# A two-stage convolution block with routed experts: logit transposes, half signals, sigmoid and token comparison moved

### What is the reference?

```python
# x: (1, 512, 512, 128) float32
def _L0_conv_ref(x, ...):                       # on _ln_c(x)
    a = sigmoid((x @ Wa1 + ba1) * (x @ Wa2 + ba2))          # 16 channels
    b = sigmoid((x @ Wb1 + bb1) * (x @ Wb2 + bb2))
    g = sigmoid(x @ Wg + bg)
    z = einsum('bikc,bkjc->bijc', a, b)
    return g * (_ln(z, ln2_g, ln2_b) @ Wz + bz)

def _L0_ffn_ref(x, gate_w, gate_b, weight1, weight2):       # on _ln_t(tokens), 64 experts, K = 8
    logits = einsum('bsd,ed->bse', x, gate_w) + gate_b
    probs = softmax(logits, axis=1)                         # over the tokens
    topv, topi = top_k(probs, K) of each expert
    pooled = sum over k of x[topi] * topv
    h = gelu(concat(pooled, 1) @ weight1)                   # each expert has its own weights
    out = concat(h, 1) @ weight2
    return zeros.at[topi].add(out * topv)                   # equal tokens add up

x = x + _L0_conv_ref(_ln_c(x), ...)
t = tokens(x)
t = t + _L0_ffn_ref(_ln_t(t), ...)
```

### What was edited?

Four things are moved; no arithmetic is added or taken away.

- In the second stage TensorE transposes the logits of a group one step later (group n - 4 in step n instead of n - 3), and behind the eight transposes of y instead of at the end of the step.
- GpSimd's addition of the first half of a group signals on a new semaphore, `y_low`. TensorE's first four transposes and VectorE's first four statistics wait for it, and the last four for `y_ready`, after the second half.
- In the first stage ScalarE's sigmoid runs three groups behind instead of two.
- In the tail the comparison of tokens on VectorE and TensorE moves behind the first expert layer, and GpSimd clears `hidden4` and `pooled1` before the gather of the places instead of behind the gather of the rows.

```diff
@@ -272,6 +272,7 @@
         h_psum = sem("h_psum")
         gated_low = sem("gated_low")
         gated = sem("gated")
+        y_low = sem("y_low")
         y_ready = sem("y_ready")
         y_psum = sem("y_psum")
         yt_ready = sem("yt_ready")
@@ -586,7 +587,7 @@
                         pool.wait_ge(xg_loaded[s], (r * (U2 // NX) + u // NX + 1) * 16)
                         pool.wait_ge(gated_low, n + 1)
                         pool.sem_inc(pool_gate, 1)
-                        G.tensor_tensor(yg[:, s, 0:HT], yg[:, s, 0:HT], xg[:, s, 0:HT], ALU.add)
+                        G.tensor_tensor(yg[:, s, 0:HT], yg[:, s, 0:HT], xg[:, s, 0:HT], ALU.add).then_inc(y_low, 1)
                         pool.wait_ge(gated, n + 1)
                         G.tensor_tensor(yg[:, s, HT:GT], yg[:, s, HT:GT], xg[:, s, HT:GT], ALU.add).then_inc(y_ready, 1)
                     for back in (3, 1) if u % ZB == 1 else ():
@@ -611,6 +612,10 @@
             G.affine_select(out=before, in_=before, compare_op=ALU.is_gt, fill=0.0,
                             base=0, pattern=[[1, P]], channel_multiplier=-1).then_inc(tail_pool, 1)
 
+            G.memset(hidden4, 0.0).then_inc(cleared, 1)
+            for v in range(NX):
+                pool.wait_ge(y_stored[v], NG // NX * 16)
+            G.memset(pooled1, 0.0).then_inc(cleared, 1)
             pool.wait_ge(cell_ready, 1)
             for k in range(K):
                 pool.indirect_dma_start(out=place_got[:, k:k + 1], out_offset=None, in_=place_cells,
@@ -622,8 +627,6 @@
                 pool.indirect_dma_start(out=rows[:, k], out_offset=None, in_=out_rows,
                                         in_offset=bass.IndirectOffsetOnAxis(ap=tok_u[:, k:k + 1], axis=0)
                                         ).then_inc(rows_in, 16)
-            G.memset(pooled1, 0.0).then_inc(cleared, 1)
-            G.memset(hidden4, 0.0).then_inc(cleared, 1)
 
             pool.wait_ge(final_ready, 1)
             for k in range(K // 2):
@@ -668,10 +671,10 @@
                             act.wait_ge(xt_psum, 2 * n + half + 1)
                             since(act, proj_ready, 2 * (n - 1) + half + 1)
                             A.activation(xT1[:, half], psum[:, half, :], ACT.Copy, bias=1.0).then_inc(xt_ready, 1)
-                    m, v = n - 2, (u - 2) % U1
+                    m, v = n - 3, (u - 3) % U1
                     if valid(m):
                         act.wait_ge(prod_ready, m + 1)
-                        rm = chunk_of(r, u, 2)
+                        rm = chunk_of(r, u, 3)
                         act.wait_ge(at_psum, 4 * rm + 4)
                         act.sem_inc(act_gate, 1)
                         blk, g = group_at(m)
@@ -1034,7 +1037,7 @@
                                 last.then_inc(ybn_done, 1)
 
                     if bn:
-                        dve.wait_ge(y_ready, n + 1)
+                        dve.wait_ge(y_low, n + 1)
                     if u == 2:
                         finish(0)
                     if u == 3:
@@ -1057,6 +1060,8 @@
                     chain(5)
                     if u == 3:
                         finish(9)
+                    if bn:
+                        dve.wait_ge(y_ready, n + 1)
                     stats(4)
                     chain(6)
                     if u == 2:
@@ -1200,20 +1205,6 @@
             V.tensor_copy(tok_u, got[:, 0])
             V.drain().then_inc(tok_ready, 1)
 
-            for k in range(K // 2):
-                V.tensor_scalar(diag[:, k], ident[:, :], got[:, 0, k:k + 1], None, ALU.mult)
-            V.drain().then_inc(diag_ready, 1)
-            dve.wait_ge(tok_row_psum, 1)
-            V.tensor_copy(tok_row, psum[:, 0, :].rearrange("p (k q) -> p k q", q=P))
-            V.drain()
-            for s in range(K // 2):
-                for t in range(K // 2):
-                    V.tensor_scalar(same[:, s, t], tok_row[:, t], got[:, 0, s:s + 1], None, ALU.is_equal)
-            V.drain()
-            for t in range(K // 2):
-                V.tensor_tensor(same_before[:, t], same[:, t, t], before, ALU.mult)
-            V.drain().then_inc(same_ready, 1)
-
             dve.wait_ge(rows_in, 16 * K // 2)
             for k in range(K // 2):
                 V.bn_stats(st3[:, k], rows[:, k])
@@ -1232,12 +1223,6 @@
             V.tensor_copy(pooled1[:, :, bass.ds(0, 32, 33)], psum[:, 1, 0:E].rearrange("p (j e) -> p j e", j=2))
             V.drain().then_inc(pooled_ready, 1)
 
-            dve.wait_ge(count_psum, 1)
-            V.tensor_scalar(tok_wf, psum[:, 5, 0:K // 2], 1.0, float(2 * N * N), ALU.min, ALU.mult)
-            V.drain()
-            V.tensor_tensor(tok_wf, tok_wf, got[:, 0], ALU.add)
-            V.drain()
-            V.tensor_copy(tok_w, tok_wf)
             dve.wait_ge(h1_done, EC)
             dve.wait_ge(last_in, 64)
             V.tensor_tensor(hpre, w1_last, psum[:, 3, :], ALU.add)
@@ -1257,6 +1242,26 @@
                 V.tensor_copy(hidden4[:, :, :, bass.ds(16 * 33 * half, 16, 33)],
                               ht[:, :, half, :, 16 * half:16 * (half + 1)])
             V.drain().then_inc(ht_ready, 1)
+            for k in range(K // 2):
+                V.tensor_scalar(diag[:, k], ident[:, :], got[:, 0, k:k + 1], None, ALU.mult)
+            V.drain().then_inc(diag_ready, 1)
+            dve.wait_ge(tok_row_psum, 1)
+            V.tensor_copy(tok_row, psum[:, 0, :].rearrange("p (k q) -> p k q", q=P))
+            V.drain()
+            for s in range(K // 2):
+                for t in range(K // 2):
+                    V.tensor_scalar(same[:, s, t], tok_row[:, t], got[:, 0, s:s + 1], None, ALU.is_equal)
+            V.drain()
+            for t in range(K // 2):
+                V.tensor_tensor(same_before[:, t], same[:, t, t], before, ALU.mult)
+            V.drain().then_inc(same_ready, 1)
+
+            dve.wait_ge(count_psum, 1)
+            V.tensor_scalar(tok_wf, psum[:, 5, 0:K // 2], 1.0, float(2 * N * N), ALU.min, ALU.mult)
+            V.drain()
+            V.tensor_tensor(tok_wf, tok_wf, got[:, 0], ALU.add)
+            V.drain()
+            V.tensor_copy(tok_w, tok_wf)
             dve.wait_ge(o_psum, 1)
             V.tensor_copy(o_sb, psum[:, 4, 0:CZ])
             V.drain().then_inc(ot_ready, 1)
@@ -1365,11 +1370,21 @@
                     n = r * U2 + u
                     m, v = n - 1, (u - 1) % U2
                     if valid(m):
-                        pe.wait_ge(y_ready, m + 1)
+                        pe.wait_ge(y_low, m + 1)
                         since(pe, yt_ready, m)
                         for t in range(GT):
+                            if t == HT:
+                                pe.wait_ge(y_ready, m + 1)
                             last = PE.transpose(psum[:, 2 + t // HT, t % HT * P:(t % HT + 1) * P], yg[:, v % NX, t], ident[:, :])
                         last.then_inc(y_psum, 1)
+                    m = n - 4
+                    if valid(m):
+                        pe.wait_ge(logit_ready, m + 1)
+                        since(pe, exp_done, m)
+                        for g in range(HT):
+                            last = PE.transpose(psum[:, 6, g * P:(g + 1) * P],
+                                                logit[:, 2 * g:2 * g + 2, :].rearrange("p t e -> p (t e)"), ident[:, :])
+                        last.then_inc(lt_psum, 1)
                     m, v = n - 2, (u - 2) % U2
                     if valid(m):
                         pe.wait_ge(yt_ready, m + 1)
@@ -1399,32 +1414,10 @@
                         if before:
                             pe.wait_ge(z_ready, before[0] + 1)
                         turn_zn(7)
-                    m = n - 3
-                    if valid(m):
-                        pe.wait_ge(logit_ready, m + 1)
-                        since(pe, exp_done, m)
-                        for g in range(HT):
-                            last = PE.transpose(psum[:, 6, g * P:(g + 1) * P],
-                                                logit[:, 2 * g:2 * g + 2, :].rearrange("p t e -> p (t e)"), ident[:, :])
-                        last.then_inc(lt_psum, 1)
-
             phase2(pe, body2)
 
             pe.drain()
             pe.sem_inc(ends, 1)
-            pe.wait_ge(diag_ready, 1)
-            pe.wait_ge(tail_pool, 5)
-            for k in range(K // 2):
-                last = PE.matmul(psum[:, 0, k * P:(k + 1) * P], ones_m, diag[:, k], start=True, stop=True)
-            last.then_inc(tok_row_psum, 1)
-
-            pe.wait_ge(same_ready, 1)
-            for t in range(K // 2):
-                for s in range(t + 1):
-                    last = PE.matmul(psum[:, 5, t:t + 1], same[:, s, t] if s < t else same_before[:, t],
-                                     ones_m[:, 0:1], start=(s == 0), stop=(s == t))
-            last.then_inc(count_psum, 1)
-
             pe.wait_ge(rows_ready, 1)
             for k in range(K // 2):
```

(13 more changed lines are left out.)

### Where does the old version spend its time?

The page is one execution under the profiler, slowest core; times in us unless marked ns, Lnnn a source line. Parts: engine busy times, 40 slices in busy tenths (PEclk is TensorE's granted clock), DMA queues, the critical chain, the costliest instruction groups (busy, mean ns, idle before and its releaser), DMA issues. The chain is left out here.

```text
span 2907.3 us, 73777 instructions
## 1 busy us (share of the span) xinstructions
PE 2459.2 (85%) x16595; PEld 2059.6 (71%) x16595; DVE 2511.9 (86%) x9891; ACT 1338.0 (46%) x3008; POOL 1836.7 (63%) x2714
## 2 busy tenths in 40 slices
PE   5999999999999977888888888888888888877716
PEld 4888888888888865776767766666767777666514
DVE  6999999999999952999899998899999999999950
ACT  3877777777777751333333333333333333333300
POOL 5988888888888854665566655555556656555420
PEclk9999999999999988999999999999999999899957
DMA  5988888888888854887778877778878878799806
GB/s 169 286 278 279 275 276 276 274 279 277 274 280 278 276 205 132 292 291 264 271 272 271 283 269 253 256 262 275 276 262 282 283 267 283 253 328 335 301 25 236
DMA packets 276382, 763.57 MB, mean 263 GB/s; under 512 B 45594, under 2 KB 78812, under 8 KB 275932
## 3 DMA queue, kind: packets, MB, share of 16 engines
q1 hardware_dynamic: 246988, 740.20, 75.8%
q10 hardware_dynamic: 28560, 19.35, 2.3%
q0 software_dynamic: 512, 0.53, 0.1%
HBM read 472.00 MB, written 287.97 MB: 261 GB/s over the span
## 5 line engine op out<-in xcount | busy, mean ns | idle before, releaser
L523 POOL TENSOR_SCALAR arena<-arena 128x128 f32<-128x128 f32 x1792 | 859.7, 493 | 198.1 <-DVE arena L826 198.1
L1307 PE MATMUL psum<-w_all,arena 128*128 128x192 f32 x4096 | 910.2, 328 | 0.1
L589 POOL TENSOR_TENSOR arena<-arena 128x512 f32<-128x512 f32 x256 | 326.1, 1274 | 614.3 <-DVE arena L997 405.9
L721 ACT ACTIVATE arena<-psum 128x1024 f32<-128x1024 f32 x256 | 262.0, 1023 | 856.2 <-PE psum L1378 846.5
L1307 PEld LDWEIGHTS psum<-w_all,arena 128*128 128x128 f32 x4096 | 627.8, 194 | 39.2 <-ACT arena L670 0.4
L1304 PE MATMUL psum<-ident,arena 128*128 128x128 f32 x2048 | 566.8, 277 | 80.3 <-ACT arena L670 57.7
L1032 DVE BATCH_NORM_STATS2 arena<-arena 128x6 f32<-128x128 f32 x2048 | 504.4, 282 | 31.8 <-POOL arena L591 27.6
L853 DVE BATCH_NORM_STATS2 arena<-arena 128x6 f32<-128x128 f32 x2048 | 506.5, 279 | 0.4 <-issue 0.3
L1378 PE MATMUL psum<-w_exp,arena 128*128 128x64 f32 x4096 | 501.1, 277 | 0.0
L1378 PEld LDWEIGHTS psum<-w_exp,arena 128*128 128x128 f32 x4096 | 495.0, 198 | 0.0
L1304 PEld LDWEIGHTS psum<-ident,arena 128*128 128x128 f32 x2048 | 288.6, 141 | 132.3 <-issue 122.0
(11 more groups left out here) (186 smaller groups left out, 3273.9 us busy)
## 6 DMA issues: line engine op xcount, KB each, us to landing
arena<-in_x_dram SPq DMA_DIRECT2D x512, 512.0 KB, 5.0
gate_dram<-arena SPq DMA_DIRECT2D x256, 512.0 KB, 5.3
arena<-gate_dram SPq DMA_DIRECT2D x256, 512.0 KB, 5.8
out_dram<-arena SPq DMA_DIRECT2D x256, 512.0 KB, 3.2
arena<-aT_dram SPq DMA_DIRECT2D x128, 256.0 KB, 5.3
aT_dram<-arena SPq DMA_DIRECT2D x64, 256.0 KB, 2.6
b_flat<-in_L_ffn_weight_dram ACTq DMA_DIRECT2D x64, 256.0 KB, 5.5
b_flat<-in_L_ffn_weight_dram SPq DMA_DIRECT2D x32, 512.0 KB, 11.0
```

The source lines that it names most:

```text
L523: norm = G.tensor_scalar(x_in[:, s, t], x_in[:, s, t], norm1[:, par, 0, i + t:i + t + 1], norm1[:, par, 1, i + t:i + t + 1], ALU.mult, ALU ...
L589: G.tensor_tensor(yg[:, s, 0:HT], yg[:, s, 0:HT], xg[:, s, 0:HT], ALU.add)
L1307: pr = PE.matmul(psum[:, 2 + 2 * half + t // 2, at:at + 4 * C + CZ], xT1[:, half, t * P:(t + 1) * P], w_all[:, :], start=True, stop=True)
```

### How fast was the old version?

| what | value |
|---|---|
| median of 3 runs | 2919.0 us (2917.62 to 2920.76) |
| the profiled execution's own time | 2909.01 us |
| its span | 2907.3 us |
| landing of the gather of places, a piece of the chain of waits | 2.39 us |

### Did it help?

Run time went down by 1.0%.

| what | before | after |
|---|---|---|
| median | 2918.3 us (2916.8 to 2920.8, 4 runs) | 2888.6 us (2884.9 to 2890.6, 4 runs) |
| the profiled execution's own time | 2909.0 us | 2890.6 us |
| its span | 2907.3 us | 2888.9 us |
| z starts (VectorE's first copy of z) | 1097.77 us | 1107.88 us |
| the last group's first gate multiplication (L997 before, L1000 after) starts | 2750.24 us | 2742.68 us |

The ratio of after to before is 0.9896 with a 95% interval of 0.9879 to 0.9913: the change makes the kernel about 30 us faster. By the last three rows of the table the second stage became 17.7 us shorter (1652.5 to 1634.8 us), the stretch from the candidate load to the end 10.5 us shorter (131.85 to 121.33 us), and the first stage ended 10 us later.

What follows compares the result with a forecast made beforehand. The prediction took VectorE to pace the first and second stages, and the comparison to head the tail's chain. From 2919 us it took 25 (second stage), 7 (tail) and 0 (first stage): 2887 us, range 2862 to 2912.

Steps and rivals of the forecast that it cites:

- The statistics start one addition earlier: Second stage: the signal after GpSimd's first half addition returns about 20 us of VectorE's 27.6 us wait.
- TensorE no longer stands at the logit transposes, so z comes earlier: Second stage: TensorE skips waiting for ScalarE's exp, returning perhaps 12 of 41.1 us idle at VectorE's z subtraction.
- Max waits for the later transposes: Second stage: max reads logit transposes now behind eight y transposes and may wait; 7 us charged.
- The first stage gains nothing, since VectorE paces it: First stage: ScalarE waits 179.7 us for VectorE's product, but VectorE sets the pace, so 0 us gained.
- VectorE waiting at the product for the later sigmoid: First stage, part of the slower case (chance 0.10): about 0.1 us lost in each of 256 groups.
- The prediction's sum for that loss: Whole kernel, slower case (chance 0.10): first-stage product waits, plus max waits eating the second stage's gain, give about 2930 us.
- The tail: Tail: row statistics begin 10 us earlier, clearings meeting the candidate search cost perhaps 3 us; 7 us less.

### Why was the prediction right, and where its terms were not?

The main cause: in the second stage VectorE sets the pace, and it stood for 27.6 us at the statistics for GpSimd's second addition. With that wait moved behind the first four statistics, on VectorE alone, the kernel took 2890.1 instead of 2914.9 us. That is 24.9 us, against 29.7 us of the full change (2918.3 to 2888.6 us). Most of the rest is the tail, whose change alone brought 10.3 us; the later sigmoid took back about 4 us.

The prediction was 2887 us. That it came within 2 us of the measured 2888.6 us is in part luck: measured alone, two of the parts gained 2.5 and 3.3 us more than was forecast, and the two others 2.4 and 4.0 us less.

- *The statistics start one addition earlier: 20 us.* Right. The wait for GpSimd fell from 27.6 to 4.5 us, and with the signal after the first half addition alone, for VectorE and TensorE, the kernel was 22.5 us faster.
- *TensorE no longer stands at the logit transposes, so z comes earlier: 12 of the 41.1 us of the z subtraction.* This step failed. The later transposes alone gave 2915.4 against 2918.0 us, within the noise, and in 1000 us of the stage the idle time at the subtraction was 19.4 against 20.4 us. TensorE's waits moved to the gate matmuls and the y transposes, which still wait for VectorE and GpSimd. The 41.1 us were also misread: about 17 us of them (41.1 less 23.8 in the groups from 1165 us on) lie in the z products ahead of the groups, which the change does not touch, and 17.0 us of the rest are "issue", not TensorE. Only 6.7 us in the groups were a wait for TensorE, so 12 us could not come back there.
- *Max waits for the later transposes: 7 us lost.* Mis-sized. Its wait in the full change is 2.2 us. The two misses nearly cancel, by luck: 12 less 7 is 5 us, where the later logit transposes alone measured 2.6 us with an interval that holds zero.
- *The first stage gains nothing, since VectorE paces it: 0.* Right that ScalarE's 179.7 us of waiting was worth nothing, and mis-sized by a little: with the later sigmoid alone the kernel was 4.0 us slower (0.6 to 7.6 by the interval). The mechanism that the prediction named for a loss, VectorE waiting at the product for the later sigmoid, came, but once and not in each of 256 groups: one wait of 2.2 us at the second product, with the later sigmoid alone and in the full change, and 0.9 us from 200 to 900 us of the full change. A longer drain at the stage's end is under 1 us: from the stage's last statistic to z the two kernels with the later sigmoid took 51.9 and 52.0 us, the six others 50.4 to 51.8 us. The rest of the 4 us stays open. The prediction's sum for that loss does not add up either: 0.1 us in 256 groups and nothing gained in the second stage give about 2938 us with its other terms (2919 + 26 - 7), not 2930.
- *The tail: 10 us earlier row statistics less 3 us for the clearings, 7 in all.* Right in both terms: from the tokens' arrival to the row statistics the trace went from 17.6 to 6.7 us, and the way from the candidate load to the tokens grew from 33.9 to 37.2 us. Left out was the end: from the first expert layer on, the trace is 2.9 us shorter. Of these, 1.6 us lie in TensorE's last product (32 matmul passes): TensorE reached it at a granted clock of 1.00 instead of 0.70, after working off the second layer with fewer gaps, and took 3.84 instead of 5.47 us. With the change of the tail alone the kernel was 10.3 us faster.

The four parts measured alone add up: the signal after the first half addition -22.5, the later logit transposes -2.6, the later sigmoid +4.0 and the tail -10.3 us make -31.4 us, and all together measured -29.7 us.

### What carries over to other kernels?

Look for the wait of the engine that paces the stage, and split the signal that it waits for: half a tile is enough to start on. Long waits of the other engines need not be worth anything: here 180 us of ScalarE in the first stage and 80 us of TensorE's matmuls in 1000 us of the second only changed their place when their order was changed. In a serial tail, work whose result is needed late goes beside a load, even if an engine then falls behind for a while, as long as it has caught up when the last load lands.

### What did the runs show of the hardware?

- A clearing on GpSimd holds some VectorE operations back entirely. Before, the sixteen comparisons took 12.38 us: the longest of them took 9.53 us and stood across two clearings that GpSimd ran one after the other from 2814.45 to 2823.13. After the change all sixteen took 3.22 us without a clearing beside them, and a cast of 16 columns that had taken 0.18 us before took 3.99 us beside the moved clearings: it ended at 2777.04, when the second of them ended (2777.02). The Trainium skill ("SBUF — State Buffer", section "Who interferes with whom") says that the two engines share a pair of ports, and that when a VectorE operation in a two-port mode, which casts and `tensor_scalar` can enter, meets a GpSimd instruction, whichever issues first gets the pair and the other blocks fully. The trace agrees that VectorE blocks; the block lasted through two clearings in a row.
- The signal after the first half addition lets VectorE run beside GpSimd's second addition, and part of the wait comes back as longer operations. The chain's operation behind the first statistic took 162 ns on average before and 228 ns after, about 8 us more in the stage; its median is 158 ns after, so a few long ones (up to 1015 ns) make the difference. The slab mean (`tensor_scalar`, 128x256) took 294 ns in each case before and 756 ns on average after. But before it had waited 5.3 us for the addition, so its wait only moved into the instruction: idle and busy time together went from 9.5 to 7.8 us. The lines of before, then of after:

```profile
L807 DVE SCALAR_TENSOR_TENSOR arena<-arena 128x16 f32<-128x16 f32 x127 | 20.6, 162 | 0.4 <-issue 0.4
...
L935 DVE TENSOR_SCALAR arena<-arena 128x256 f32<-128x256 f32 x8 | 2.4, 294 | 7.1 <-POOL arena L591 5.3 <-POOL arena L550 1.8
```

```profile
L810 DVE SCALAR_TENSOR_TENSOR arena<-arena 128x16 f32<-128x16 f32 x128 | 29.1, 228 | 0.0
...
L938 DVE TENSOR_SCALAR arena<-arena 128x256 f32<-128x256 f32 x8 | 6.0, 756 | 1.8 <-POOL arena L551 1.8
```

- The first stage, unchanged in six of the kernels, gave way to z between 1097.8 and 1106.5 us in their traces. The scatter lies ahead of the drain: the stage's last statistic came between 1046.7 and 1055.2 us. Differences of a few microseconds there can't be read from one pair of traces.
